# Starting the next batch's sparse q, k, v one query tile sooner

### What is the reference?

```python
# x: (4, 512, 256); 16 heads of 16; all float32
q, k, v = [top4_of_16_by_magnitude(heads(x @ w.T)) for w in (wq, wk, wv)]   # the other 12 become 0
s = causal(q @ k.T / 4)
a = softmax(keep_64_largest_of_each_row(s)) @ v
x = layernorm(x + a @ wo.T)
x = layernorm(x + cross_attention(x, ctx))          # 64 context rows, 16 heads
gate = top2_of_8(softmax(x @ router_w + router_b))  # all 8 experts are computed, then gated
x = layernorm(x + sum_e(gate_e * (gelu((gate_e * x) @ w1_e + b1_e) @ w2_e + b2_e)))
```

### Which lines change?

`START` goes from 8 to 0. The slot's number in the batch, less `START`, is the step g of the chain, and j takes its step i in the slot where g - 4j = i. So j = 0 begins in slot 0 of qt 0 and not of qt 1, and j = 3 has its last step in slot 4 of qt 2 and not of qt 3. On DVE (steps 2 to 5) one and a half row tiles fall in qt 0, two in qt 1 and a half in qt 2; before it was one and a half in qt 1, two in qt 2 and a half in qt 3. The loads of the rows move with it on SP: the first two of a batch are issued at the end of the tile in front, j = 2 and j = 3 in qt 0.

```diff
-START = 8
+START = 0
 ...
             def tile_io(b, qt, more):
                 c = QT * b + qt
                 load_rows(c, qt % 2)
+                if c == 0:
+                    load_next(0, 0)
+                    load_next(0, 1)
+                if c >= 2:
+                    spread_gates(c - 2)
                 if more and qt == 0:
-                    load_next(b, 0)
-                    load_next(b, 1)
-                if not isinstance(c, int) or c >= 2:
-                    spread_gates(c - 2)
-                if more and qt in (1, 2):
-                    load_next(b, qt + 1)
+                    load_next(b, 2)
                 if not isinstance(c, int) or c >= 2:
                     store(c - 2)
+                if more and qt == 0:
+                    load_next(b, 3)
+                if qt == QT - 1 and b + 1 < B - 1:
+                    load_next(b + 1, 0)
+                    load_next(b + 1, 1)
```

### What does the profiler show before the change?

The page is one execution under the profiler, slowest core; times in us unless marked ns, Lnnn a source line. Parts: engine busy times, 40 slices in busy tenths (PEclk is TensorE's granted clock), DMA queues, the critical chain, the costliest instruction groups (busy, mean ns, idle before and its releaser), DMA issues. The chain is left out here.

```text
span 1656.6 us, 26324 instructions
## 1 busy us (share of the span) xinstructions
PE 1269.5 (77%) x6475; PEld 995.7 (60%) x6475; DVE 1352.0 (82%) x3197; ACT 1169.5 (71%) x3186; POOL 918.6 (55%) x1492
## 2 busy tenths in 40 slices
PE   5378887785889787776688888786688889776587
PEld 2256675564767575564666666465576767565465
DVE  7689989988788999988878899999868585989811
ACT  1287787885879787885687777786687887887321
POOL 4547785543748675643547675653455565444323
PEclk8588897887899998786698899687698999798588
DMA  7000000000000000000000000000000000000000
GB/s 222 0 5 4 18 1 20 1 1 26 2 24 1 24 1 20 1 1 13 14 8 18 8 17 8 14 1 7 14 1 21 7 15 8 14 1 4 14 4 17
DMA packets 21858, 24.66 MB, mean 15 GB/s; under 512 B 3881, under 2 KB 19266, under 8 KB 21698
## 3 DMA queue, kind: packets, MB, share of 16 engines
q1 hardware_dynamic: 18128, 20.66, 4.0%
q10 hardware_dynamic: 3570, 2.24, 0.5%
HBM read 20.73 MB, written 2.17 MB: 14 GB/s over the span
## 5 line engine op out<-in xcount | busy, mean ns | idle before, releaser
L1018 PE MATMUL psPU<-w_o,w_q 128*128 128x240 f32 x1024 | 303.5, 445 | 73.2 <-DVE keep L1353 73.1
L566 POOL TENSOR_TENSOR prob<-prob,keep 128x128 f32<-128x128 f32 (+3 forms) x256 | 250.1, 997 | 160.5 <-DVE keep L1353 160.2
L1018 PEld LDWEIGHTS psPU<-w_o,w_q 128*128 128x128 f32 x1024 | 224.6, 233 | 136.4 <-issue 114.6
L999 PE MATMUL psSF<-k_t,q_h 128*128 128x256 f32 (+3 forms) x512 | 223.2, 536 | 83.6 <-ACT S_all L759 46.7
L598 POOL TENSOR_TENSOR thresh<-fetched,turn_to 128x2 f32<-128x2 f32 x96 | 70.1, 731 | 315.6 <-DVE fetched L1420 315.4
L1339 DVE TENSOR_TENSOR_SCAN count<-apart,twos 128x128 f32<-128x128 bf16 (+3 forms) x256 | 216.1, 885 | 13.5 <-ACT apart L805 10.5
L796 ACT ACTIVATE over<-S_all,thresh 128x128 bf16<-128x128 f32 (+3 forms) x256 | 142.2, 565 | 85.4 <-POOL thresh L598 72.5
L1026 PEld LDWEIGHTS psO<-v_s,prob_t 128*128 128x128 f32 x1280 | 172.0, 206 | 11.0 <-issue 7.1
L1010 PE MATMUL psPU<-ident,prob 128*128 128x128 f32 x640 | 117.5, 303 | 70.5 <-ACT prob_t L840 64.5
L1026 PE MATMUL psO<-v_s,prob_t 128*128 128x17 f32 x1280 | 165.9, 267 | 0.5 <-ACT prob_t L836 0.5
L1374 DVE MAX8 eight<-count 128x8 f32<-128x512 f32 (+2 forms) x332 | 156.7, 514 | 9.8
(11 more groups left out here) (205 smaller groups left out, 2918.9 us busy)
## 6 DMA issues: line engine op xcount, KB each, us to landing
gate_b<-gate_rows SPq DMA_DIRECT2D x16, 512.0 KB, 3.6
w<-in_w SPq DMA_DIRECT2D x2, 2048.0 KB
x_rows<-in_x SPq DMA_DIRECT2D x16, 128.0 KB, 2.2
out<-fin SPq DMA_DIRECT2D x16, 128.0 KB
x_n<-in_x_t SPq DMA_DIRECT2D x12, 128.0 KB, 3.6
w_qkv<-in_w_qkv SPq DMA_DIRECT2D x1, 768.0 KB, 5.9
prob_t<-in_x_t SPq DMA_DIRECT2D x4, 128.0 KB, 3.3
gate_b<-in_ctx_t ACTq DMA_DIRECT2D x4, 128.0 KB
```

Source lines behind the costliest of these rows:

```text
L566: nc.gpsimd.tensor_tensor(E, E, keep[k][:, 0:W], ALU.mult).then_inc(prob_ready, 1)
L999: nc.tensor.matmul(out, q_h[h % 4][:, :], k_t[:, h // 8, ds(half_of(b) * T, W)], start=True, stop=False)
L1018: nc.tensor.matmul(psP[:, 0:WARM], w_q2[:, 0, 0:P], w_o[:, 0, 0:WARM], start=True, stop=True)
```

### How long did it take before?

| what | value |
|---|---|
| time, median of 3 runs | 1670.14 us (1665.11 to 1671.98) |
| the profiled execution, its time and span | 1658.44 us, 1656.6 us |
| busy: PE, DVE, ACT, POOL | 77%, 82%, 71%, 55% of the span |
| mean granted clock of TensorE | 0.837 |

### What was predicted before the run?

DVE was taken to bound the third tile (qt 2), with idle time in qt 0. Batches 1 and 2 gain about 8 us each, batch 0 2 us: together 18, taken as 15 for imperfect fill; 1655 us, range 1636 to 1676.

### Did it help?

The edit cost 1.4% of the run time.

The change makes the kernel slower: 1684.96 us, median of 11 runs (1679.05 to 1695.38), against 1665.11 us for the kernel before in as many; the ratio is 1.0135, 95% interval 1.0114 to 1.0156. The profiled execution after took 1688.99 us, its span is 1687.2 us. TensorE's mean granted clock hardly moved, 0.835 against 0.837. The prediction counted from 1670.14 us, the median of the first three runs.

The account below looks back on a forecast made before the run.

Parts of the forecast that it names:

- qt 0 was to cost 27 us: First tile of batches 0 to 2: some 7 us remain unfilled in batches 1 and 2, 13 us in batch 0.
- What comes in: Choosing steps moved into qt 0: one and a half row tiles, 15 us of DVE, at an estimated 10 us each.
- What can be filled: DVE's waits in qt 0 that moved choosing steps could use: 9 us, leaving some 7 us of added length.
- The two waits that it named: DVE in qt 0 waits 5.4 us for cross-attention scores and 3.6 us for the last values; both can be filled.
- Batch 0's qt 0 was to cost 13 us: Batch 0's first tile, only 42 us long with no tile before it: costs 13 us, leaving that batch 2 us gain.
- qt 1 was to cost 6 us: Second tile: took one and a half row tiles almost for free; half a one more costs 2 us a batch.
- qt 2 was to give back 36 us: Third tile, bound by DVE: taking three quarters of its choosing steps away gives back some 12 us a batch.
- qt 3 was to give back 15 us: Fourth tile: losing its half row tile of choosing steps gives back 5 us a batch.
- The other side that the prediction named: qt 0 has no room, so 15 us lengthen it; hand-overs stall; qt 2 returns 8 us; about 1685 us; slower 0.21.
- Its stalled hand-overs between the engines: Part of the slower case: the chain's hand-overs between four engines stall qt 0's short slots too, 5 us a batch.
- Its third share: DVE busy 78.84 of 100 us where batch 3 has no choosing steps, set against 92.96 mostly in batch 2's qt 2.

### Why was the prediction wrong?

The main cause of the measured outcome: the change moves the choosing steps of VectorE (DVE), nine instructions for each row tile of the next batch, out of a tile in which DVE had time for most of them into the first tile of each batch, where they soon run out of waits to fill. In qt 0 DVE is busy 17.7, 19.0 and 20.1 us longer and the tiles of batches 0 to 2 grew by 21.5, 14.5 and 13 us, 49 together. With sixteen such steps of DVE alone added to the otherwise untouched qt 0 of batch 3, that tile grew by 9 us and the kernel from 1664.12 to 1673.95 us; with the whole chain added the tile grew by 11.5 us; with the other engines' part alone, in eight slots, by 1.5, in a tile whose own spread is 3 us. These copies show the cause for qt 0 of batches 1 and 2. The accounts of qt 1 and qt 3 below are read from traces, and no run tested them.

The prediction was 1655 us, a gain of 15; the tiles measured a loss of 26.5 us in the profiled executions, the medians one of 20. Its terms, one by one, in sums over batches 0 to 2:

- **qt 0 was to cost 27 us (7, 7 and 13) and cost 49.** This is the step that failed first, and it failed in two sizes. What comes in was put at 15 us, from an estimate of 10 us for a row tile's nine steps, with four of them unmeasured; the scans among those take 1.75 us and more, a row tile takes 10.8 us, and sixteen steps land in the measured tile, three of which the prediction counted to qt 1, so that DVE's busy time rose by 18 to 20 us. What can be filled was put at 9 us in batches 1 and 2 (15 less 9 is 6; the prediction wrote 7); DVE's idle time fell by only 4 and 6 us (17.9 to 14.0 and 17.4 to 11.3). The two waits that it named were filled, for the cross-attention scores from 5.4 to 0.9 or 0.4 us and for the last values from 3.6 to 2.2 or 0.7, but others came in their place, such as 1.3 us of DVE for GpSimd's last product of the row tile before. With thirteen steps of DVE alone, in batch 3's qt 0, 9.4 us were filled, so such time was there to be had, for steps that wait for nobody.
- **Batch 0's qt 0 was to cost 13 us and cost 21.5.** It has no tile in front and no long wait to fill: of the 9.4 us for its first scores 8.2 lie ahead of its first max over the scores, where its length begins. The delayed weights of the experts are not to blame for the growth: with their loads put back to the head of the slots the tile took 65.0 us against 65.5. DVE was busy 17.7 us longer, and its idle time grew by 4, almost all of it one wait of 4.3 us for ACT. That wait is a hand-over of the chain: ACT has to evict the next batch's first projection, waits 2.9 us for PE to make it, and only then classifies the scores that DVE needs. The first line is PE's, the second ACT's, of after (start, us, engine and line):

```profile
75.39 3.56 PE L978 MATMUL psPU<-w_qkv,x_n 128*128 128x512 f32 x4
...
78.98 0.60 ACT L736 ACTIVATE raw_n<-psPU 128x512 f32<-128x512 f32 x1 [2.91 <-PE psPU L978]
```

- **qt 1 was to cost 6 us and cost 16.** It had held one and a half row tiles of choosing nearly for free (64 to 79 us against 70 without), and half a one more was to be nearly free as well. By the mark the measured tile gains only two steps, and DVE is busy some 4 us longer in each; still the tiles grew by 5.5, 5 and 5.5 us, and DVE's idle time did not fall at all. Part of that is again a wait for GpSimd's products, which rose from 1.2 us to 2.4, 3.2 and 3.2; the rest is open.
- **qt 0 and qt 1 together** depend less on where the mark lies: 33 us were to be lost there for 60 us of DVE, so that 27 us of its waits would be filled. The tiles grew by 65 us for 67 to 68 us of DVE, so that DVE's idle time fell by only 3 us. The fill is the term that was most wrong.
- **qt 2 was to give back 36 us and gave back 35.5**, in parts of 8.5, 8.5 and 18.5. The size was right on average, by luck in part: it was scaled from a tile without the steps that was read at 80 us and that takes 86.5, for three quarters of the steps, while sixteen of eighteen left the measured tile. After the change the three tiles take 83 to 87 us, as long as batch 3's without any step, and with thirteen steps of DVE alone in batch 3's qt 2 it took 88.0.
- **qt 3 was to give back 15 us and gave back 3.** Only two steps left each measured tile, 4.0 us, 12 of the 21 us by which DVE's busy time fell in all three; the rest is other instructions that took less time. The time became waits: in batch 1 the wait for the cross-attention scores rose from 2.7 to 6.9 us, and one of 3.9 us for the router's exponentials is new. Which engine paces qt 3 was not tested.

The errors of 22, 10 and 12 us add up to the distance between the gain of 18 us in the sum and the loss of 26.5. The other side that the prediction named, about 1685 us, came true in its number and only in part in its reason. It had all 15 us lengthen qt 0, since the idle time there was no room; the time could be filled in part, and the growth of 14.5 and 13 us came with more steps. Its stalled hand-overs between the engines, 5 us a batch, are seen in batch 0 (4.3 and 1.3 us), while in batch 3 the whole chain took 2.5 us more than DVE's steps alone, which is within the spread. The number is luck in part: 15 and 5 us lost and 8 given back, with the prediction's own 2 us for qt 1 and 5 for qt 3, make 9 us a batch, which would have been about 1697 us.

The argument also had a flaw of form. It compared busy shares, 81.60 of 100 us in qt 0 with 92.96 in qt 2, and took the fuller tile to be the one bound by DVE. Its third share, 78.84 for batch 3 without such work, is of a stretch that lies half in qt 3. With the steps out of both, DVE has 20 us idle in the one (84.5 - 64.5) and 22 us in the other (86.5 - 64.1). It was fuller because the steps lay there, in idle time that was mostly free.

### What carries over to other kernels?

A high busy share in a stage may be the sign that filler work is well placed there: before moving filler, compare the same stage with and without it, and price the last piece, not the average, since the first pieces fill waits and the last lengthen the stage. Price both ends of the move, by what the receiving stage can still take in and by what the giving stage is held up by once it is lighter; here a microsecond of VectorE cost 0.9 us in the one and was worth 0.6 and 0.1 us in the others. Where a stage is measured by a mark, count how much of the moved work falls between two marks: here that was sixteen steps where the stages' own numbering said thirteen. A stage of the same loop that runs without the filler, here the last batch, is the bench for it: copies of single parts laid into it tell the parts' prices within one trace, as far as the stage's own spread lets them (3 us here).

### What did the runs show of the hardware?

DVE's long steps make GpSimd's instructions slower although GpSimd has nothing more to do. With sixteen choosing steps of DVE (VectorE), on tiles of 128x768, added alone, GpSimd's busy time in batch 3's qt 0 rose from 44.83 to 55.84 us for 98 and 97 instructions. Its costliest group there, of before and of that run (count, busy us and mean ns; idle before):

```profile
L566 POOL TENSOR_TENSOR prob<-prob,keep 128x128 f32<-128x128 f32 (+1 forms) x18 | 12.9, 737 | 10.1 <-DVE keep L1353 10.1
```

```profile
L571 POOL TENSOR_TENSOR prob<-prob,keep 128x128 f32<-128x128 f32 (+1 forms) x17 | 18.9, 1132 | 7.8 <-DVE keep L1362 7.8
```

The same product took 739 ns in batch 2's qt 0 before the change and 1120 ns after. The Trainium skill, page "SBUF — State Buffer", section "SBUF: two separate sides", says that GpSimd and a DVE instruction with two SBUF inputs exclude each other on a shared port pair for a whole instruction; the growth from 737 to 1132 ns agrees in direction, and no run here parts blocking from sharing.

The steps themselves became cheaper by the move: the scan's median fell from 2.226 to 1.760 us, and DVE's whole busy time by 16.4 us. The same steps, added for DVE alone, are dearer in one tile than in another: the scan takes 1.751 us in batch 3's qt 0 and 2.468 in its qt 2, while the reduce over one input takes 0.947 in both. The first two lines are of the run with thirteen steps in qt 0, the others of the run with the same thirteen in qt 2:

```profile
L1268 DVE TENSOR_REDUCE grp_n<-mag_n x3: 946/947/947, 1204.3 to 1247.2; 128x48 f32<-128x768 f32 x3
L1274 DVE TENSOR_TENSOR_SCAN nth_n<-same_n,hit_n x3: 1750/1751/1751, 1214.2 to 1257.3; 128x768 bf16<-128x768 bf16 x3
...
L1268 DVE TENSOR_REDUCE grp_n<-mag_n x3: 947/947/949, 1351.9 to 1401.3; 128x48 f32<-128x768 f32 x3
L1274 DVE TENSOR_TENSOR_SCAN nth_n<-same_n,hit_n x3: 2280/2468/2469, 1365.7 to 1410.8; 128x768 bf16<-128x768 bf16 x3
```

That GpSimd's load in qt 2 makes them dearer there fits the same rule, but no run changed that load alone. The kernel as a whole shows that less busy time on the busiest engine can go with a longer kernel.
